# Return rows as integers, lower weight parts between scatters, and expert choice by index of maximum in a fused attention and mixture-of-experts layer

## The diff under test

Three things change. The return row of a token is written as an int32 bit pattern into its column of the scattered row, so GpSimd's return scatter takes it straight from xe; the two casts on VectorE and their tile go, and a reload of an xe buffer waits for the return scatters of the expert that used it. GpSimd's twelve lower weight parts are issued one behind each return scatter of experts 0 to 3. The two experts of a token come from the instruction that gives the index of each maximum, and the one-hot rows are made by comparing with a row of expert numbers.

```diff
@@ constants
-    f[:, P + SM_REV:P + SM_REV + E] = E - np.arange(E)
+    f[:, P + SM_IOTA:P + SM_IOTA + E] = np.arange(E)
...
-        f[:, P + SM_FLAT + k * NT:P + SM_FLAT + (k + 1) * NT] = E * CAP + k * T + token + 1
+        f[:, P + SM_FLAT + k * NT:P + SM_FLAT + (k + 1) * NT] = E * CAP + k * T + token
...
-    d[:, D + 1] = 2 * T + np.arange(E * CAP)
+    d[:, D + 1] = (2 * T + np.arange(E * CAP)).astype(np.int32).view(np.float32)
@@ sync engine, loads of xe
                 if e >= 4:
                     sp.wait_ge(ye_done, 3 * (e - 3))
-                    sp.wait_ge(ret_done, 2 * (e - 3))
+                    sp.wait_ge(returned[e % 2], 48 * ((e - 4) // 2 + 1))
@@ gpsimd
-            gp.tensor_scalar(x2a[:, :, D + 1], small[:, SM_TOK:SM_TOK + NT], 1.0, 0.0, ALU.mult, ALU.add).then_inc(return_rows, 1)
-            gp.tensor_scalar(x2b[:, :, D + 1], small[:, SM_TOK:SM_TOK + NT], float(T), 1.0, ALU.add,
+            gp.tensor_scalar(x2a[:, :, D + 1].bitcast(I32), small[:, SM_TOK:SM_TOK + NT], 1.0, 0.0, ALU.mult, ALU.add).then_inc(return_rows, 1)
+            gp.tensor_scalar(x2b[:, :, D + 1].bitcast(I32), small[:, SM_TOK:SM_TOK + NT], float(T), 1.0, ALU.add,
                              ALU.mult).then_inc(return_rows, 1)
...
-                gp.wait_ge(label_done, i + 1)
-                link(gp.tensor_scalar(f, pos[:, :, 0:n], -float(CAP), float(E * CAP), ALU.mult, ALU.add))
+                gp.wait_ge(which_done, (first + n))
+                link(gp.tensor_scalar(f, which[:, 0:n, 0:2].rearrange("p t k -> p k t"), float(CAP), -1.0, ALU.mult, ALU.add))
                 link(gp.tensor_tensor(f, f, table(SM_FLAT, i), ALU.subtract))
...
-            for n in range(SPLIT_VE, 3 * E):
-                w_split_third(n)
...
             for e in range(E):
                 gp.wait_ge(ye_done, 3 * (e + 1))
-                gp.wait_ge(ret_done, 2 * (e + 1))
                 for j in range(3):
                     n = P if j < 2 else 64
                     gp.indirect_dma_start(
-                        back, bass.IndirectOffsetOnAxis(ap=ret[0:n, e % 4, j:j + 1], axis=0),
+                        back, bass.IndirectOffsetOnAxis(ap=xe[0:n, e % 4, j, D + 1:D + 2].bitcast(I32), axis=0),
                         ye[0:n, e % 2, j, :], None).then_inc(returned[e % 2], 16)
+                    if SPLIT_VE + 3 * e + j < 3 * E:
+                        w_split_third(SPLIT_VE + 3 * e + j)
@@ vector, route(i)
                 link_all([ve.max(top[:, t, :], lg[:, t, :]) for t in range(n)])
                 ve.tensor_tensor(gap[:, 0:n], top[:, 0:n, 1], top[:, 0:n, 0], ALU.subtract).then_inc(gap_done, 1)
-                link(ve.tensor_tensor(w, g.unsqueeze(1).to_broadcast(both),
-                                      top[:, 0:n, 0:2].rearrange("p t k -> p k t").unsqueeze(3).to_broadcast(both), ALU.is_equal))
-                link(ve.tensor_tensor(w, w, rev.unsqueeze(1).to_broadcast(both), ALU.mult))
-                for k in range(2):
-                    link(ve.tensor_reduce(pos[:, k, 0:n], w[:, k], AX, ALU.max))
-                    link(ve.tensor_tensor(pick[:, k, 0:n], pos[:, k, 0:n].unsqueeze(2).to_broadcast([P, n, E]),
-                                          rev.to_broadcast([P, n, E]), ALU.is_equal))
-                    if k == 0:
-                        link(ve.scalar_tensor_tensor(out=w[:, 1], in0=pick[:, 0, 0:n], scalar=-2.0 * E, in1=w[:, 1],
-                                                     op0=ALU.mult, op1=ALU.add))
+                for t in range(n):
+                    ve.max_index(which[:, t, :], top[:, t, :], lg[:, t, :]).then_inc(which_done, 1)
+                ve.wait_ge(which_done, first + n)
+                iota = small[:, SM_IOTA:SM_IOTA + E].unsqueeze(1).to_broadcast([P, n, E])
+                link_all([ve.tensor_tensor(pick[:, k, 0:n], which[:, 0:n, k].unsqueeze(2).to_broadcast([P, n, E]), iota,
+                                           ALU.is_equal) for k in range(2)])
                 ve.tensor_tensor(label[:, 0:n], pick[:, 0, 0:n], pick[:, 1, 0:n], ALU.add).then_inc(label_done, 1)
@@ vector, expert_in(e)
-                if e >= 4:
-                    ve.wait_ge(returned[e % 2], 48 * ((e - 4) // 2 + 1))
-                ve.wait_ge(xe_in[e % 4], 32 * (e // 4 + 1))
-                ve.tensor_copy(ret[:, e % 4, 0:2], xe[:, e % 4, 0:2, D + 1]).then_inc(ret_done, 1)
-                ve.tensor_copy(ret[0:64, e % 4, 2:3], xe[0:64, e % 4, 2, D + 1:D + 2]).then_inc(ret_done, 1)
```

More of the change, by code:

```diff
@@ L28 @@
 I32 = mybir.dt.int32
+U32 = mybir.dt.uint32
 P = 128
@@ L61 @@
 SPLIT_VE = 12
-SM_HEAD, SM_ROW, SM_REV, SM_TOK, SM_DUMP, SM_FLAT, SM = 0, 4, 8, 16, 32, 64, 96
+SM_HEAD, SM_ROW, SM_IOTA, SM_TOK, SM_DUMP, SM_FLAT, SM = 0, 4, 8, 16, 32, 64, 96
 LAG = 3
@@ L200, in layer_kernel @@
         top = sb("top", [P, TR, E], F32, actx)
-        pos = sb("pos", [P, 2, TR], F32, actx)
+        which = sb("which", [P, TR, E], U32, actx)
         label = sb("label", [P, TR, E], BF16, actx)
@@ L225, in layer_kernel @@
         ye = sb("ye", [P, 2, 3, D], F32, ectx)
-        ret = sb("ret", [P, 4, 3], I32, ectx)
         y01 = sb("y01", [P, B, 2, TR, D], F32, ectx)
@@ L269, in layer_kernel @@
         var_done, rstd_done, x2_done, x2b_done = map(sem, ("var_done", "rstd_done", "x2_done", "x2b_done"))
-        gap_done, egap_done, label_done = map(sem, ("gap_done", "egap_done", "label_done"))
+        gap_done, egap_done, which_done, label_done = map(sem, ("gap_done", "egap_done", "which_done", "label_done"))
         slot_done, index_done, rows_done, return_rows = map(sem, ("slot_done", "index_done", "rows_done", "return_rows"))
@@ L277, in layer_kernel @@
         ab_filled, gate_done, h_done, h_hi_done, h_split = map(sem, ("ab_filled", "gate_done", "h_done", "h_hi_done", "h_split"))
-        w3_done, yT_done, yb_filled, ye_done, ret_done = map(sem, ("w3_done", "yT_done", "yb_filled", "ye_done", "ret_done"))
+        w3_done, yT_done, yb_filled, ye_done = map(sem, ("w3_done", "yT_done", "yb_filled", "ye_done"))
         returned = [sem("returned_even"), sem("returned_odd")]
@@ L469, in prepare_indices @@
             def prepare_indices(i):
-                n = GROUPS[i][1]
+                first, n = GROUPS[i]
                 f = flat[:, :, 0:n]
-                gp.wait_ge(label_done, i + 1)
-                link(gp.tensor_scalar(f, pos[:, :, 0:n], -float(CAP), float(E * CAP), ALU.mult, ALU.add))
+                gp.wait_ge(which_done, (first + n))
+                link(gp.tensor_scalar(f, which[:, 0:n, 0:2].rearrange("p t k -> p k t"), float(CAP), -1.0, ALU.mult, ALU.add))
                 link(gp.tensor_tensor(f, f, table(SM_FLAT, i), ALU.subtract))
@@ L761, in route @@
             def route(i):
-                n = GROUPS[i][1]
-                g, w = lg[:, 0:n], tmp[:, :, 0:n]
-                both = [P, 2, n, E]
+                first, n = GROUPS[i]
+                g = lg[:, 0:n]
                 ve.wait_ge(spare_filled, count("LG", i))
@@ L774, in route @@
                 ve.wait_ge(spare_free, count("LG", i))
-                rev = small[:, SM_REV:SM_REV + E].unsqueeze(1)
                 link_all([ve.max(top[:, t, :], lg[:, t, :]) for t in range(n)])
                 ve.tensor_tensor(gap[:, 0:n], top[:, 0:n, 1], top[:, 0:n, 0], ALU.subtract).then_inc(gap_done, 1)
-                link(ve.tensor_tensor(w, g.unsqueeze(1).to_broadcast(both),
-                                      top[:, 0:n, 0:2].rearrange("p t k -> p k t").unsqueeze(3).to_broadcast(both), ALU.is_equal))
-                link(ve.tensor_tensor(w, w, rev.unsqueeze(1).to_broadcast(both), ALU.mult))
-                for k in range(2):
-                    link(ve.tensor_reduce(pos[:, k, 0:n], w[:, k], AX, ALU.max))
-                    link(ve.tensor_tensor(pick[:, k, 0:n], pos[:, k, 0:n].unsqueeze(2).to_broadcast([P, n, E]),
-                                          rev.to_broadcast([P, n, E]), ALU.is_equal))
-                    if k == 0:
-                        link(ve.scalar_tensor_tensor(out=w[:, 1], in0=pick[:, 0, 0:n], scalar=-2.0 * E, in1=w[:, 1],
-                                                     op0=ALU.mult, op1=ALU.add))
+                for t in range(n):
[4 more added lines that the diff above has]
+                                           ALU.is_equal) for k in range(2)])
                 ve.tensor_tensor(label[:, 0:n], pick[:, 0, 0:n], pick[:, 1, 0:n], ALU.add).then_inc(label_done, 1)
```

## The computation

```python
gate_logits = xt @ Wg + bg                       # T = 2048 tokens, E = 8 experts
top_v, top_i = jax.lax.top_k(gate_logits, 2)
expert_label = one_hot(top_i, E).sum(axis=1)
seq = cumsum(expert_label, axis=0) * expert_label
valid = (seq > 0) & (seq <= capacity)            # capacity = 320
flat_idx = where(valid, arange(E) * capacity + seq - 1, E * capacity)
disp = zeros(E * capacity + 1, d).at[flat_idx].set(src)[:-1].reshape(E, capacity, d)
h = silu(disp @ W1[e]) * (disp @ W2[e])          # 128 -> 512
out = h @ W3[e]                                  # 512 -> 128
y = (softmax(top_v)[:, :, None] * out_flat[flat_idx at top_i]).sum(axis=1)
x = layernorm(x + y)
```

## Where the time went without the edit

| what | value |
|---|---|
| time, median of 3 runs | 290.64 us (290.51 to 291.98) |
| span of the profiled execution | 289.0 us |
| busy: PE | 177.8 us (62%) |
| busy: DVE | 200.4 us (69%) |
| busy: POOL | 173.9 us (60%) |
| busy: ACT | 137.4 us (48%) |
| GpSimd's return scatters, L548 | 24 times, 941 ns each |
| twelve lower weight parts on GpSimd, L440 | 1258 ns each (median) |

### One profiled run, no edit

How to read it: one execution, slowest core, us unless ns; L and a number is a source line. 1 busy time by engine, 2 the same in 40 slices (tenths; PEclk the granted TensorE clock), 3 DMA queues, 4 the chain that set the end, 5 groups by cost and what they waited for, 6 DMA issues and landing times.

```text
span 289.0 us, 5352 instructions
## 1 busy us (share of the span) xinstructions
PE 177.8 (62%) x1808; PEld 141.0 (49%) x1808; DVE 200.4 (69%) x574; ACT 137.4 (48%) x290; POOL 173.9 (60%) x235
## 2 busy tenths in 40 slices
PE   1358969698896978689474042002499999991000
PEld 0034746475664856458364042002389999981000
DVE  1237497979999799997975564852957677781282
ACT  3136479658465754747442110940145666650034
POOL 7153377475596945969468776889901444347282
PEclk9999568859577565857555555555759999997555
DMA  6487789584013840000001000104000222001744
GB/s 181 153 202 210 229 246 335 172 228 137 2 57 113 241 140 2 10 11 31 9 21 37 20 29 28 37 28 98 5 0 3 71 54 57 27 23 41 200 111 130
DMA packets 31242, 26.96 MB, mean 93 GB/s; under 512 B 2544, under 2 KB 27888, under 8 KB 31088
## 3 DMA queue, kind: packets, MB, share of 16 engines
q1 hardware_dynamic: 27312, 22.13, 26.5%
q0 software_dynamic: 1792, 3.44, 3.7%
q10 hardware_dynamic: 2112, 1.05, 1.2%
HBM read 16.89 MB, written 11.06 MB: 97 GB/s over the span
## 4 chain that ended last, share of the span: by engine, by line
DVE 32%; issue 23%; POOL 20%; PE 14%; DMA 6%; ACT 3%; SPq 1%; POOLq 0%; ACTq 0%; DVEq 0%
POOL returned L548 8%; POOL dispatched L498 5%; DVE nmax L823 4%; DVE ret L889 3%; DVE vx_lo L726 3%; DVE nmax L828 2%; DVE o L756 2%; PE s_bank L964 2%; PE s_bank L958 2%; PE t_bank L984 2%; POOL rstd L521 2%; DMA y<-returned 2%; DMA half<-c_half 2%; PE t_bank L979 1%; DVE qk_lo L719 1%
## 5 line engine op out<-in xcount | busy, mean ns | idle before, releaser
L548 POOL DMA_INDIRECT returned<-ye,ret x24 | 22.6, 941 | 34.9 <-DVE ye L898 29.7
L616 ACT ACTIVATE p<-t_bank 128x512 f32<-128x512 f32 x32 | 19.0, 593 | 27.6 <-PE t_bank L984 27.4
L310 POOL TENSOR_TENSOR p_lo<-p,p_hi 128x512 f16<-128x512 f32 x21 | 24.3, 1161 | 12.3 <-ACT p_hi L617 11.7
L446 POOL TENSOR_TENSOR o_lo<-o,o_hi 128x256 f16<-128x256 f32 x32 | 23.1, 721 | 13.9 <-ACT o_hi L567 13.8
L663 ACT ACTIVATE gate<-s_bank 128x320 f32<-128x320 f32 x32 | 14.0, 437 | 24.0 <-PE t_bank L1126 24.0
L823 DVE TENSOR_REDUCE nmax<-s_bank 128x8 f32<-128x512 f32 x32 | 21.6, 678 | 4.9 <-PE s_bank L964 4.9
L567 ACT ACTIVATE o_hi<-o 128x256 f16<-128x256 f32 x32 | 13.3, 416 | 24.6 <-DVE o L756 20.2
L908 DVE TENSOR_TENSOR h<-gate,t_bank 128x320 f32<-128x320 f32 x32 | 15.4, 483 | 13.4 <-ACT gate L663 13.4
L463 POOL TENSOR_SCALAR qx<-q,f32c 96x512 f16<-96x512 f16 x24 | 16.6, 699 | 10.2 <-DMA q<-qk_parts 10.0
L1001 PE MATMUL o_bank<-vx_hi,p_hi 128*128 128x66 f16 x128 | 21.4, 232 | 1.7 <-DVE p_lo L310 1.5
L958 PE MATMUL s_bank<-half 32*128 32x512 bf16 x32 | 15.7, 490 | 10.0 <-POOL qx L463 8.8
(11 more groups left out here) (159 smaller groups left out, 672.0 us busy)
## 6 DMA issues: line engine op xcount, KB each, us to landing
w_raw<-W SPq DMA_DIRECT2D x24, 256.0 KB, 5.5
qk_parts<-qk_hi SPq DMA_DIRECT2D x8, 256.0 KB, 2.1
returned<-zero SPq DMA_DIRECT2D x1, 2048.0 KB, 13.2
y<-returned SPq DMA_DIRECT2D x8, 256.0 KB, 4.6
q<-qk_parts SPq DMA_DIRECT2D x12, 128.0 KB, 2.7
k<-qk_parts SPq DMA_DIRECT2D x12, 128.0 KB
dispatched<-c_disp SPq DMA_DIRECT2D x1, 1300.0 KB, 7.0
xe<-dispatched SPq DMA_DIRECT2D x8, 130.0 KB, 2.3
```

The lines of the kernel that those rows point to most:

```text
L310: engine.tensor_tensor(p_lo[:, n % 2, :], p32[:, n % 2, :], p_hi[:, n % 2, :], ALU.subtract).then_inc(p_lo_done[n % 2], 1)
L446: gp.tensor_tensor(o_lo[:, j].rearrange("p s (g c) -> p s g c", g=NG), o32[:, n % 2, :].rearrange("p (g s c) -> p s g c", g=NG, s=2), o_hi ...
L548: gp.indirect_dma_start(back, bass.IndirectOffsetOnAxis(ap=ret[0:n, e % 4, j:j + 1], axis=0), ye[0:n, e % 2, j, :], None).then_inc(returne ...
```

## A guess before measuring

VectorE's cast was taken to hold up the start of the expert stage, then TensorE to set the pace, about 6.2 us per expert. Sum: 290.6 - 5.5 - 1 + 7.5 + 1 = 292.6; predicted 292.5 us, 287.5 to 297.5.

## Timing with the edit

Run time went up by 2.1%.

The changed kernel takes 297.33 us (296.53 to 298.35); the kernel before took 291.31 us beside it. The ratio is 1.0206, 95% interval 1.0171 to 1.0242: slower by about 6 us, clear of the noise. The profiled span grew from 289.0 to 294.6 us.

The account below looks back on a forecast made before the run.

Parts of the forecast that it names:

- The removed cast gives back 5.5 us: Start of the expert stage: without VectorE's 8.56 us cast expert 0 begins near 201.2, not 209.7; 5.5 us counted.
- Routing gives 1 us: Choice of experts: shorter steps replace seven linked VectorE steps, saving some 0.8 us a group; perhaps 1 us reaches the end.
- The reload comes 10.1 us after expert 0's ye, wanted after 5.6, so TensorE stands 4.5 us: Expert 4's reload of xe waits for expert 0's three scatters, with two 1.23 us parts between; TensorE stands about 4.5 us.
- Each later reload comes 1 us later, 7.5 us in all: Experts 1 to 3: GpSimd's round takes 7.2 us against 6.2, so each later reload slips 1 us; 7.5 in all.
- VectorE's subtractions beside GpSimd's may stretch this by 1 us: Expert stage: VectorE's subtractions running beside GpSimd's weight parts may lengthen the reload delays by 1 us.

## Looking back

### Why the prediction was right on the direction, and which step failed

The prediction said slower, 292.5 us with 287.5 to 297.5; it came to 297.33, at the upper edge. That it lies inside is in part luck, as both sides of the sum were too small: gains of 6.5 us and losses of 8.5 were forecast, and the profiles have gains of 9.4 (up to the first expert's result) and losses of 14.9 (from the first expert's result to the last's). The main cause of the slower time is that the lower weight parts, which run on GpSimd between the return scatters, hold up VectorE's subtraction h_lo (the low part of an expert's inner result) while the experts run; the reload of xe (the buffers of the experts' rows), which waits for those scatters, comes second. With the parts moved to VectorE ahead of the experts the changed kernel fell from 297.3 to 289.1 us; with eight buffers and no reload it fell to 292.2; with both it took 282.9.

- *The removed cast gives back 5.5 us.* The mechanism was right: the cast stood behind GpSimd's run of parts, for 8.56 us instead of 0.16. It measured 7.2 us, between VectorE's first subtraction for expert 0 and that expert's result. TensorE also came to its full clock sooner: its granted clock averaged 0.87 in 200 to 210 us, while before the change it was 0.50 in 210 to 215; how much of the 7.2 us this gave was not measured. What released the cast was the parts' leaving that stretch, not the integer rows: the kernel before with its casts, but with the parts on VectorE, had the same cast at 0.16 us and took 285.6 us.
- *Routing gives 1 us.* Undersized. The new routing alone took 287.6 against 290.8 us, about 3.
- *The reload comes 10.1 us after expert 0's ye, wanted after 5.6, so TensorE stands 4.5 us.* This held: ye, expert 0's weighted result, was done at 213.47, the rows were in and TensorE began its transposes at 223.74, after standing 4.56 us. *Each later reload comes 1 us later, 7.5 us in all* was wrong in form: TensorE stood before experts 4 and 6 alone, 8.9 us: the standing before expert 4 left time for expert 5's rows, which waited for a result from ahead of it, but it delayed the result that expert 6's rows waited for. A fall of the granted clock, to 0.51 for 6 us behind the first standing and for 3.5 us behind the second, was in no term. With the parts out of the way the reload's whole price was 4.8 us between the first and the last expert's result.
- *VectorE's subtractions beside GpSimd's may stretch this by 1 us.* This is the step that failed. With eight buffers, so without any reload, the parts alone cost 10.0 us: h_lo had 31.3 us of busy time against 15.4 before the change, an expert's result came every 9.1 us instead of 6.2, and VectorE, busy 29.2 of 30 us, had become what sets the pace. The profile before had the warning: the cast, which ended with GpSimd's run of parts after 8.56 us, showed an engine kept out, not slowed. The prediction read it as the price of the cast, and moved the same instructions beside 32 subtractions at 1 us in all.

A rival for that last point, a longer GpSimd list that delays scatters, fell: fills of 1.34 us in the same places left h_lo at 0.48 us and the experts' results 6.23 us apart. The Trainium skill's page "SBUF — State Buffer", section "Who interferes with whom", says of a VectorE instruction with two SBUF inputs that it "contends with a GpSimd instruction that reads SBUF, not with one that only writes it". The traces agree: h_lo, with two such inputs, goes from 0.48 to about 1.9 us beside a part, and beside a fill it stays. An instruction with one of its two inputs in PSUM, VectorE's first subtraction for expert 0 in the kernel before, took 0.49 us at 200.71, in the middle of GpSimd's run of parts. No run separates the reading from other differences between a part and a fill. The cast, with a single input, was kept out as well; that its wait went when the parts went is shown by 0.16 us, in what way they kept it out is not.

The two prices add up, 10.0 and 4.8 to 14.9 us, though the pieces differ: in the changed kernel only six of the twelve parts held up an h_lo by more than 0.2 us (24.5 us of busy time, about 9 over), and four met none at all, as they ran while VectorE had nothing to do behind a reload (0.00 us busy from 223.7 to 227.0). Taking the standing of 8.9 us away therefore gave those parts something to hold up, and gave back 5.1 us of time.

### What to carry to other kernels

Before moving work into another engine's idle gaps, list what that engine's neighbours run in those gaps: a GpSimd subtraction of 1.3 us cost VectorE about 1.4 us each time it met h_lo, while VectorE itself had 9.85 us of idle time ahead of the first expert in which all of them fitted. Even that place had neighbours: with the parts there, two of GpSimd's last scatters ahead of the experts took 1.50 us instead of 0.96. The move still paid, by 8.2 us in the changed kernel. When an instruction takes fifty times its usual length, try moving what stands beside it before removing it. And where a buffer takes over what a small tile held, look up who frees the buffer: here it went from a result that was ready to a scatter that had landed, and cost 4.8 us until the buffers were eight.

### What the runs showed of the hardware that was not expected

A VectorE cast of two elements a partition stayed out for the rest of a back-to-back run of GpSimd subtractions, about seven of 1.25 us, and ended with the last of them (209.67 against 209.65); it was not let in between two. A single part delayed h_lo until 0.3 to 0.4 us after it had ended, although, with eight buffers, the record of h_lo begins 0.2 to 0.4 us before that of the part in eleven of twelve cases; why the later record goes first is not shown here. In the other direction GpSimd was let in: beside VectorE's back-to-back parts of 0.61 us its index instructions on 128x4 elements took 0.48 to 0.55 us instead of 0.19 to 0.25. TensorE's granted clock fell to 0.51 behind standings of 4.56 and 4.38 us, and did not fall behind one of 1.89 us (0.95 on either side of it in the kernel with the parts on VectorE).
